# Up-projection of a mixture of experts with the weights as the stationary operand, fetched per tile

### Which function is being tuned?

```python
logits = jnp.einsum('btd,ed->bte', xn, router_w)
probs = jax.nn.softmax(logits / TEMP, axis=-1)
w, idx = jax.lax.top_k(probs, K)                       # K = 2 of E = 8
wdense = jnp.sum(jax.nn.one_hot(idx, E, dtype=w.dtype) * w[..., None], axis=-2)
h = jax.nn.silu(jnp.einsum('btd,edf->betf', xn, W1))   # up: 256 -> 1024
y = jnp.einsum('betf,efd->betd', h, W2)                # down: 1024 -> 256
out = jnp.einsum('bte,betd->btd', wdense, y) + res
```

### What does the change do?

The up-projection's operands are exchanged: the weights become the stationary operand, in blocks of 128 by 128, and the turned rows the moving one, of 128 columns. The result in PSUM then has the expert's width on its partitions, which is the layout that the down-projection wants, so the turning of the activations by TensorE and the copy of it by VectorE are gone. SiLU writes straight into `act1T`, the operand of the down-projection. The up weights are no longer loaded during the attention: for each tile, SyncE fetches that expert's 1 MB in four DMAs into `w1h`, two halves of 512 KB in `arena`, each as soon as the up half that used it has ended. The down-projection is cut in two, the first half between the two up halves of the next tile. ScalarE's loop keeps its order: SiLU of half 0, SiLU of half 1, copy of the rows. Four semaphores of the table code are shared by the two layers.

```diff
-        act1 = flat[:, 1024:]
+        w1h = [arena[:, NT * TOP1 * D + k * KC * 512:][:, 0:KC * 512].rearrange("p (c n) -> p c n", c=KC) for k in range(2)]
...
-                            n = E1 * KC * I1 // NT
-                            sp.dma_start(arena[:, bass.ds(i * n, n)], a["w1"][:, bass.ds(i * n, n)]).then_inc(sem("we_in1"), 16)
+                            n = E1 * FC * D // NT
                             sp.dma_start(arena[:, bass.ds(i * n + W2AT, n)], a["w2"][:, bass.ds(i * n, n)]).then_inc(sem("we_in1"), 16)
...
-                    for t in range(3):
-                        load(t)
+                    def up_weights(t, k):
+                        at = load_values(mybir.EngineType.SP, tabs[1], t + NTAB[1], 1, (E1 - 1) * WSTEP[1])[0]
+                        blocks = a["w1"].rearrange("p (b n) -> p b n", n=512)
+                        wait(sp, f"eg_mm1_{k}", t)
+                        for c in range(KC):
+                            sp.dma_start(w1h[k][:, c, :], blocks[:, bass.ds(at + (c * 2 + k), 1), :].squeeze(1)).then_inc(sem(f"w1h_in{k}"), 16)
+
+                    load(0)
+                    up_weights(0, 0)
+                    up_weights(0, 1)
+                    load(1)
+                    up_weights(1, 0)
+                    load(2)
+                    up_weights(1, 1)
                     with sp.Fori(0, n) as t:
+                        up_weights(t + 2, 0)
                         load(t + 3)
+                        up_weights(t + 2, 1)
                         row = sp.snap(t * P)
                         sp.wait_ge(sem("y_c1"), t + 1)
                         sp.dma_start(ys[1][bass.ds(row, P), :], yo1).then_inc(sem("y_st1"), 16)
...
                 def rows(t):
                     act.wait_ge(sem("ehT_mm1"), t + 1)
-                    wait(act, "eg_mm1", t * 2)
+                    wait(act, "eg_mm1_1", t)
                     copy(ein1, ps[0][:, 0:D]).then_inc(sem("ehT_c1"), 1)
 
                 def silu(t, k):
-                    act.wait_ge(sem("eg_mm1"), t * 2 + k + 1)
-                    wait(act, "eaT_mm1", t * 2 + k - 1)
-                    act.activation(act1[:, k * 512:(k + 1) * 512], ps[2 + k][:], ACT.Silu).then_inc(sem("silu1"), 1)
+                    act.wait_ge(sem(f"eg_mm1_{k}"), t + 1)
+                    wait(act, f"ey_mm1_{k}", t)
+                    act.activation(act1T[:, k * 512:(k + 1) * 512], ps[2 + k][:], ACT.Silu).then_inc(sem(f"silu1_{k}"), 1)
...
                 with dve.Fori(0, n) as t:
-                    for k in range(2):
-                        dve.wait_ge(sem("eaT_mm1"), t * 2 + k + 1)
-                        dve.wait_ge(sem("ey_mm1"), t)
-                        dve.tensor_copy(act1T[:, k * 512:(k + 1) * 512], ps[4 + k][:]).then_inc(sem("eaT_c1"), 1)
-                    dve.wait_ge(sem("ey_mm1"), t + 1)
+                    dve.wait_ge(sem("ey_mm1_1"), t + 1)
                     dve.wait_ge(sem("y_st1"), t * 16)
                     dve.tensor_copy(yo1, ps[6][:, 0:D]).then_inc(sem("y_c1"), 1)
...
-                pe.wait_ge(sem("we_in1"), 16 * 2 * NT)
+                pe.wait_ge(sem("we_in1"), 16 * NT)
 
                 def rows(t):
                     pe.wait_ge(sem("hin1"), t * 16 + 16)
+                    wait(pe, "ehT_c1", t)
                     turn(ps[0], gat[:, 0, :]).then_inc(sem("ehT_mm1"), 1)
 
-                def up(t, k, at):
-                    wait(pe, "silu1", t * 2 + k - 1)
-                    product(ps[2 + k][:], lambda c: ein1[:, c * P:(c + 1) * P],
-                            lambda c: arena[:, bass.ds(at + c * I1 + k * 512, 512)]).then_inc(sem("eg_mm1"), 1)
+                def up(t, k):
+                    pe.wait_ge(sem(f"w1h_in{k}"), t * 16 * KC + 16 * KC)
+                    wait(pe, f"silu1_{k}", t)
+                    for f in range(4):
+                        mm = product(ps[2 + k][:, f * P:(f + 1) * P], lambda c: w1h[k][:, c, f * P:(f + 1) * P],
+                                     lambda c: ein1[:, c * P:(c + 1) * P])
+                    mm.then_inc(sem(f"eg_mm1_{k}"), 1)
+
+                def down(t, k, at):
+                    pe.wait_ge(sem(f"silu1_{k}"), t + 1)
+                    for f in range(k * 4, k * 4 + 4):
+                        mm = pe.matmul(ps[6][:, 0:D], act1T[:, f * P:(f + 1) * P], arena[:, bass.ds(at + W2AT + f * D, D)],
+                                       start=f == 0, stop=f == FC - 1)
+                    mm.then_inc(sem(f"ey_mm1_{k}"), 1)
 
                 rows(0)
                 pe.wait_ge(sem("ehT_c1"), 1)
                 for k in range(2):
-                    up(0, k, weights_at(1, 0, 1)[0])
+                    up(0, k)
                 rows(1)
                 with pe.Fori(0, n) as t:
-                    at, nxt = weights_at(1, t, 2)
+                    at = pe.snap(weights_at(1, t, 1)[0] * 512)
                     pe.wait_ge(sem("ehT_c1"), t + 2)
-                    for k in range(2):
-                        up(t + 1, k, nxt)
-
-                        for f in range(4):
-                            mm = pe.transpose(ps[4 + k][:, f * P:(f + 1) * P], act1[:, (k * 4 + f) * P:(k * 4 + f + 1) * P], ident)
-                        mm.then_inc(sem("eaT_mm1"), 1)
+                    up(t + 1, 0)
+                    pe.wait_ge(sem("y_c1"), t)
+                    down(t, 0, at)
+                    up(t + 1, 1)
                     rows(t + 2)
-                    pe.wait_ge(sem("y_c1"), t)
-                    for f in range(FC):
-                        if f % 4 == 0:
-                            pe.wait_ge(sem("eaT_c1"), t * 2 + f // 4 + 1)
-                        mm = pe.matmul(ps[6][:, 0:D], act1T[:, f * P:(f + 1) * P], arena[:, bass.ds(at + W2AT + f * D, D)],
-                                       start=f == 0, stop=f == FC - 1)
-                    mm.then_inc(sem("ey_mm1"), 1)
+                    down(t, 1, at)
```

More of the change, by code:

```diff
@@ L223, in build @@
         WR, CB = (wr0, wr1), (C_BASE0, C_BASE1)
-        WSTEP = (XW0, KC * I1)
+        WSTEP = (XW0, KC * I1 // 512)
         TILES = (T0, T1)
@@ L458, in results @@
                     pool.wait_ge(sem("ehT_mm1"), n + 2)
+                    for k in range(2):
+                        pool.wait_ge(sem(f"w1h_in{k}"), n * 16 * KC + 2 * 16 * KC)
             attention(0)
@@ L823, in tables @@
                 en, nt = EN[l], NTAB[l]
-                dve.wait_ge(sem(f"cnt_mm{l}"), 1)
+                dve.wait_ge(sem("cnt_mm"), l + 1)
                 link(dve.tensor_scalar(cnti[0:en, 0:1], TP[0:en, 0:1], P - 1.0, None, ALU.add))
@@ L829, in tables @@
                 add(tail[l][:], TP[0:1, 64:64 + en], con[0:1, CB[l]:CB[l] + en]).then_inc(sem(f"tails{l}"), 1)
-                done(dve.tensor_scalar(ntb[0:en, :], ones[0:en, :], cnt[0:en, 0:1], None, ALU.mult), f"ntiles{l}")
-                dve.wait_ge(sem(f"start_mm{l}"), 1)
+                done(dve.tensor_scalar(ntb[0:en, :], ones[0:en, :], cnt[0:en, 0:1], None, ALU.mult), "ntiles")
+                dve.wait_ge(sem("start_mm"), l + 1)
                 link(dve.tensor_copy(start[0:en, 0:1], QK[0:en, 0:1]))
@@ L842, in tables @@
                 link(dve.tensor_scalar(wgt, own, con[0:en, C_EID:C_EID + 1], float(WSTEP[l]), ALU.mult, ALU.mult))
-                done(dve.tensor_copy(ge, row), f"own{l}")
-                dve.wait_ge(sem(f"tab_mm{l}"), 1)
+                done(dve.tensor_copy(ge, row), "own")
+                dve.wait_ge(sem("tab_mm"), l + 1)
                 dve.tensor_scalar(tabs[l][:, 0:nt], TP[0:1, 0:nt], float(DUMMY[l]), None, ALU.add)
@@ L1059, in tables @@
                 pe.matmul(TP[0:en, 0:1], picked[l][:], oneb[:, 0:1], start=True, stop=True)
-                pe.matmul(TP[0:1, 64:64 + en], oneb[:, 0:1], picked[l][:], start=True, stop=True).then_inc(sem(f"cnt_mm{l}"), 1)
-                pe.wait_ge(sem(f"ntiles{l}"), 1)
+                pe.matmul(TP[0:1, 64:64 + en], oneb[:, 0:1], picked[l][:], start=True, stop=True).then_inc(sem("cnt_mm"), 1)
+                pe.wait_ge(sem("ntiles"), l + 1)
                 pe.matmul(QK[0:en, 0:1], tri, cnt[0:en, 0:1], start=True, stop=True)
                 pe.matmul(QK[0:1, 4:5], ones[0:en, 0:1], cnt[0:en, 0:1], start=True, stop=True)
-                pe.matmul(QK[:, 8:8 + en], ntb[0:en, :], tri, start=True, stop=True).then_inc(sem(f"start_mm{l}"), 1)
-                pe.wait_ge(sem(f"own{l}"), 1)
+                pe.matmul(QK[:, 8:8 + en], ntb[0:en, :], tri, start=True, stop=True).then_inc(sem("start_mm"), 1)
+                pe.wait_ge(sem("own"), l + 1)
                 pe.matmul(TP[0:1, 0:nt], ones[0:en, 0:1], oh[0:en, 2, 0:nt], start=True, stop=True)
-                pe.matmul(TP[0:1, nt:2 * nt], ones[0:en, 0:1], oh[0:en, 3, 0:nt], start=True, stop=True).then_inc(sem(f"tab_mm{l}"), 1)
+                pe.matmul(TP[0:1, nt:2 * nt], ones[0:en, 0:1], oh[0:en, 3, 0:nt], start=True, stop=True).then_inc(sem("tab_mm"), 1)
             def weights_at(l, t, count):
```

### What did one profiled run look like?

How to read it: one execution, slowest core, us unless ns; L and a number is a source line. 1 busy time by engine, 2 the same in 40 slices (tenths; PEclk the granted TensorE clock), 3 DMA queues, 4 the chain that set the end, 5 groups by cost and what they waited for, 6 DMA issues and landing times.

```text
span 1392.5 us, 23993 instructions
## 1 busy us (share of the span) xinstructions
PE 1214.6 (87%) x6196; PEld 946.7 (68%) x6197; DVE 582.3 (42%) x1920; ACT 584.0 (42%) x1584; POOL 427.7 (31%) x538
## 2 busy tenths in 40 slices
PE   4999999998379999995699999999929999999950
PEld 3777778775268888884578788788715676676730
DVE  1246776766512222221246666666651222222213
ACT  2445656652034444442577777777402111211100
POOL 1005555546500000002655776663330000000026
PEclk9689999997589999997799999999659999999975
DMA  6253333332544444443443344342110111011024
GB/s 214 93 163 113 117 113 120 115 111 74 169 136 155 154 151 153 155 153 118 126 136 119 106 143 136 113 128 88 50 61 30 34 34 34 30 34 34 31 63 140
DMA packets 100081, 147.80 MB, mean 106 GB/s; under 512 B 14016, under 2 KB 82624, under 8 KB 99648
## 3 DMA queue, kind: packets, MB, share of 16 engines
q1 hardware_dynamic: 81792, 102.65, 23.1%
q0 software_dynamic: 15360, 41.96, 9.4%
q10 hardware_dynamic: 2880, 2.62, 0.6%
HBM read 89.90 MB, written 57.28 MB: 106 GB/s over the span
## 4 chain that ended last, share of the span: by engine, by line
PE 76%; POOL 6%; ACT 5%; issue 5%; SPq 3%; DMA 3%; DVE 2%; POOLq 1%; DVEq 0%; ACTq 0%
PE ps L923 30%; PE ps L1143 9%; PE ps L966 8%; PE ps L917 7%; PE ps L954 6%; PE ps L1048 6%; PE ps L1105 4%; PE ps L974 4%; PE ps L1136 2%; POOL arena L400 2%; ACT arena L555 2%; POOL lists L387 2%; SPq L303 1%; ACT probs L474 1%; DMA lists<-rows,gpos 1%
## 5 line engine op out<-in xcount | busy, mean ns | idle before, releaser
L378 POOL TENSOR_TENSOR ypos<-yrow,zeros 128x8 uint32<-128x8 uint32 (+1 forms) x17 | 3.7, 216 | 572.9 <-DMA ys<-qT 305.5
L923 PE MATMUL ps<-arena,attnT 128*128 (+1 forms) x360 | 158.8, 565 | 2.7 <-ACT attnT L474 2.6
L474 ACT ACTIVATE probsT<-ps 128x512 f32<-128x512 f32 x200 | 120.3, 602 | 81.0 <-PE ps L974 43.5
L954 PEld LDWEIGHTS ps<-vv,probsT 128*128 128x128 f32 x1024 | 132.3, 201 | 21.5 <-issue 20.5
L606 ACT ACTIVATE probs<-ps 128x512 f32<-128x512 f32 x74 | 44.2, 597 | 236.1 <-PE ps L1136 232.3
L923 PE MATMUL ps<-arena,gat 128*128 x584 | 141.1, 385 | 0.0
L954 PE MATMUL ps<-vv,probsT 128*128 128x17 f32 x1024 | 135.3, 268 | 0.2 <-ACT probsT L474 0.2
L1143 PE MATMUL ps<-arena,probsT 128*128 x576 | 130.3, 379 | 0.0
L1143 PEld LDWEIGHTS ps<-arena,probsT 128*128 128x128 f32 x576 | 106.6, 190 | 13.0
L923 PEld LDWEIGHTS ps<-arena,gat 128*128 128x128 f32 x584 | 106.1, 192 | 12.4
L887 DVE COPY probsT<-ps 128x512 f32<-128x512 f32 x72 | 49.8, 692 | 122.6 <-PE ps L1136 122.6
(11 more groups left out here) (207 smaller groups left out, 2164.6 us busy)
## 6 DMA issues: line engine op xcount, KB each, us to landing
gat<-lists SPq DMA_DIRECT2D x191, 128.0 KB, 2.1
ys<-probsT SPq DMA_DIRECT2D x72, 256.0 KB, 2.2
arena<-in_w SPq DMA_DIRECT2D x32, 512.0 KB
arena<-in_we SPq DMA_DIRECT2D x16, 768.0 KB, 4.3
ys<-zeros SPq DMA_DIRECT2D x39, 128.0 KB, 2.1
ys<-qT SPq DMA_DIRECT2D x36, 128.0 KB, 1.7
ctxk<-in_ctx SPq DMA_DIRECT2D x32, 128.0 KB, 2.1
ctxv<-in_ctx SPq DMA_DIRECT2D x32, 128.0 KB, 2.1
```

Of the source, the lines that this page charges most:

```text
L474: return act.activation(dst, src, ACT.Copy)
L923: mm = pe.matmul(dst, lhs(c), rhs(c), start=c == 0, stop=c == KC - 1)
L954: mm = pe.matmul(AV[:, hd * VW:(hd + 1) * VW], probsT[:, g % 2, n, :], vv[:, hd, :], start=True, stop=True)
```

### What were the times without the change?

| what | value |
|---|---|
| time, median of 3 runs | 1408.95 us (1405.14 to 1412.11) |
| profiled execution, span on the chip | 1392.5 us (the one number that this execution has) |
| TensorE matmul busy in that span | 1214.6 us, 87% |
| VectorE, ScalarE, GpSimd busy | 582.3, 584.0, 427.7 us |
| store of a tile's result, `ys<-qT` | 36 times, 128 KB each, 1.7 us to landing |
| load of a tile's rows, `gat<-lists` | 128 KB each, 2.1 us to landing |
| load of weights during attention, `arena<-in_we` | 768 KB each, 4.3 us to landing |
| loop of the second mixture, 1060 to 1345 us: TensorE busy, granted clock | 281.03 of 285.00 us, 1.00 |

### Faster or slower?

New time over old: 1.0194, so slower.

The changed kernel takes 1427.16 us (median of 4 runs, 1422.03 to 1439.71), the kernel before 1407.05 us in the same comparison (4 runs, 1398.42 to 1412.11). The ratio of the runs is 1.0194, with a 95% interval of 1.0113 to 1.0275: slower, clear of the noise, though whether by 2% or more stays open. It is not the ratio of the medians, which is 1.0143: it comes out as the mean of the changed kernel's four runs, 1429.0 us, over the mean of the two faster runs of the kernel before (1398.42 and 1405.14), 1401.8; with all four of them it would be 1.0163. The profiled executions span 1420.3 us and 1392.5 us, 27.8 us apart; the medians differ by 20.1 us, and runs of one kernel scatter by 14 to 18 us. The profiled execution after is the fastest of its four runs; that of the kernel before is about 4 us faster than the fastest of its four (a run's time lies about 2 us above its span).

A forecast was written before the change was run, and what follows sets the result against it. TensorE was taken to bound the loop of 36 tiles: 7.98 us a tile, less 0.88 of turns, plus 1.40 of waiting, gives 8.50. That is 19 us more, from 1408.95 to 1428 us, range 1412 to 1450.

The forecast's parts named there:

- The direction: Whole kernel: slower, 1428 us against 1408.95; chances slower 0.83, same 0.07, faster 0.10.
- the removed turns: TensorE in the loop: eight 128-column turns of the activations at 0.11 us go, 0.88 us less a tile.
- The chain: Each loop tile: down-projection's end, second SiLU, copy of rows, next up-projection; TensorE idles 1.40 us.
- the size of the up half: Up-projection in the loop: sixteen 128-column passes, weight loads hidden, keep an up half at 1.71 us; TensorE's work 7.10 a tile.
- the 19 us forecast for 36 tiles: Loop: a tile grows from 7.98 to 8.50 us, 0.52 x 36 = 19 us more.
- The start: Start of the kernel: a gain of perhaps 1 us.
- The other side of the forecast: Loop: copy does not wait behind the second SiLU, or the wait is met early; tile 7.10, kernel about 1378 us; faster 0.10.
- The weights in time: Loop: 1 MB of weights a tile arrives in time, each half-buffer free about 5 us before its next use.
- The attention: Attention stage: 8 MB less to load, but it stays bound by TensorE.

### Why the prediction held, and where its sum was off

The main cause of the slowdown is a wait that the change puts into each of the 36 tiles: SiLU of the second half now writes the buffer that the down-projection reads, so it waits for the down-projection's end; the copy of the next tile's rows stands behind it in ScalarE's program, and TensorE's next up-projection needs that copy. TensorE idles 1.39 us a tile for it, more than the 0.66 us of work that the change takes off TensorE (7.98 to 7.32 us a tile). With the copy put ahead of that SiLU, and nothing else altered, the tile fell from 8.71 to 7.25 us and the kernel to 0.9864 of the time before the change; with one more SiLU put into the chain the tile rose by 0.50 us, to 9.21.

- The direction. The prediction said slower, 1428 us within 1412 to 1450, because the new wait costs more than the removed turns. The kernel took 1427.16 us; by the ratio of the runs that is 1.94% more than before (1.13 to 2.75%), by the medians 1.43%.
- The chain from the end of the down-projection through the second SiLU and the copy of the rows to the next up-projection. It was priced from pitches of the profile before at 0.29 us from TensorE's end to SiLU, 0.49 from SiLU to copy, 0.38 for the copy and 0.24 to the matmul, 1.40 us. Measured after the change: 0.26, 0.49, 0.38 and 0.26, 1.39 us. ScalarE's program order alone makes the copy wait; it doesn't read what SiLU writes. The Trainium skill, "TensorE: Matmul & The Clock Gate", section "Architectural detail: the array is 16× 32×32, not 1× 128×128", says that ScalarE's queue is a strict first-in, first-out one. By that rule an instruction that is ready stays behind one that waits, and the trace agrees: in the tile that starts at 1229.71 us TensorE was through with the turn of the copy's input at 1235.30, and the copy began at 1237.78; with the copy put ahead of that SiLU, it began 0.20 us after that point.
- The step that failed: the size of the up half. The prediction took the 0.11 us of a 128-column turn for "a quarter of 0.43", the pass of 512 columns, and so kept an up half, now sixteen passes of 128 columns, at 1.71 us. They took 1.86 and 1.78 us, 0.22 us a tile more. Of that, 0.07 in each half is the pass itself, 0.111 us instead of 0.107 (the turns' own rows gave 16 x 0.11 = 1.76), and 0.08 is paid once a tile behind the idle time, since with the copy put ahead of the SiLU, and so no idle time, the first half took 1.78 us too. Behind the idle time the first weight load starts 0.03 us ahead of the first pass, in the second half 0.22 us; that this makes the 0.08 is not shown. Without any fetch of weights in the loop the second half took 1.78 us as well, so the traffic isn't the reason. TensorE's work was therefore 7.32 us and not 7.10, the tile 8.71 and not 8.50, and the loop's 35 tiles between first and last store 25.6 us longer; the 19 us forecast for 36 tiles were about 7 too few.
- On the pass: the same page of the Trainium skill, section "Wait — 56ns, not 53.3ns?", states a fixed cost of about 2.5 ns for each matmul at 2.4 GHz. For the twelve more passes of an up half that is an estimate of 0.03 us by that page; the trace has 0.07, so it agrees in sign, and the measured number decides.
- That the median came within 1 us of the forecast is partly luck: the forecast had 19 us for the loop, where the traces show 25.6 between the first store and the last, and the medians of runs that scatter by 14 to 18 us happen to lie 20.1 apart. The profiled executions lie 27.8 us apart, 25.6 in the loop, 1.3 before its first store and 0.9 behind its last one.
- The start, on which the prediction put perhaps 1 us. The first store came 1.28 us later: the first two up halves started 0.71 us later, behind the DMA of their weights, and took 6.33 us instead of 5.02, at a granted clock of 0.55 instead of 0.70; 0.74 was won back behind them.
- The other side of the forecast: if the copy didn't wait, a tile of 7.10 us and about 1378 us. With the copy put ahead of the second SiLU the tile took 7.25 us and the kernel 1377.42, though beside runs of the kernel before at 1394 us and not at 1407; between the first store and the last it was 25.8 us faster than before the change, not the 31 that 7.10 us would give for 35 tiles.
- The weights in time. The prediction took them to arrive. They did: behind the first up halves no wait of TensorE in the loop ended on a DMA. Each half-buffer was free for 6.9 us, where the prediction had about 5. In the tile that starts at 1229.71 us the second half's two DMAs are issued from 1236.47 on and land in a median of 2.8 us, and their use begins at 1242.0. Without any fetch in the loop the tile still took 8.60 us.
- The attention. The prediction gave the 8 MB less of loads there no gain, and none is seen: the count of the loop reaches VectorE at 1040.78 and 1040.85 us in the two traces. But in three variants with the same program ahead of the loop it comes anywhere between 1035.94 and 1051.18 us, so a gain or a loss of a few us stays open. VectorE's busy time, 51 us lower, bought nothing: before the change TensorE was busy for all of the 250 us between 1090 and 1340, so it did not wait for VectorE's copies.

### What carries over to other kernels?

Where an operand buffer is written by a shorter route, look at who still reads it, and at what stands behind the new wait in the writer's program: here a copy that could have begun 2.3 us earlier stood behind a SiLU that had to wait. Price such a chain by pitches of the profile, and set it against the work removed (0.88 us of turns less 0.22 us of dearer passes against 1.39 us of wait). If the order of two independent instructions can be exchanged, do that before judging the change: here it turned 1.9% slower into 1.4% faster.

### What did the runs show of the hardware?

- ScalarE's 512-column SiLU has a duration of 0.60 us in the rows, but a following instruction starts 0.47 to 0.50 us after it; only the pitch adds up in a chain.
- Weight loads of 128 by 128 in float32 hide almost wholly behind a pass of 128 columns: 0.111 us a pass against 0.107 for a quarter of a 512-column one. Behind the idle time of 1.39 us the sixteen passes took 0.08 us more.
- An idle time of 1.39 us (1.23 by the rows' modelled ends) in every tile of 8.71 us did not lower TensorE's granted clock: 1.00 over 250 us, as before the change.
- At the start of the loop, behind a stretch from 1045 to 1047 us in which TensorE was busy for a third of the time at a granted clock of 0.50 (1.2 GHz), the first two up halves ran at 0.55 on the mean after the change and at 0.70 before it.
- The stages ahead of the loop vary by as much as the runs scatter: with the same program there, the loop's count came at 1035.94 and 1040.85 us in the traces with a granted clock of 0.91 and 0.92 over the first 200 us, and at 1047.63 and 1051.18 us in those with 0.84 and 0.83. The 35 tiles behind it, at a granted clock of 1.00, took 35 times the pitch of one tile in each of the four (305.02, 253.58, 301.16 and 322.16 us).
- 1 MB of weights a tile went through beside rows and results at 151 GB/s with the tile at 8.71 us and at 181 GB/s with the tile at 7.25 us, and in neither case did TensorE wait for it in the steady loop.
